# Opening routing of a two-pool expert layer: order of the comparisons, the tanh and the rank matmuls, and places handed on by choice

## The diff under test

On VectorE, the comparisons, one-hot sum and scan of pool 0 come ahead of the last steps of pool 1's norm. On ScalarE, pool 0's tanh comes ahead of pool 1's first rows. On TensorE, pool 0's rank matmuls come ahead of pool 1's first transposes. In each pool, the places are written and signalled once for each choice, and GpSimd waits for the first choice's places ahead of the first scatters and for the second's ahead of the others.

```diff
@@ scalar
             lx_copy(pools[0], h)
+        gap_tanh(pools[0])
         for j in range(4):
             normalise(pools[1], j)
-        gap_tanh(pools[0])
@@ vector, places
+                at = 0 if q.p == 2 else q.t0
                 for k in range(2):
                     link(nc.vector.tensor_tensor(plane(q, 1), plane(q, 2 + k), place.rearrange("p (e t) -> p e t", e=E),
                                                  ALU.mult))
                     link(nc.vector.tensor_reduce(per_token(q, "pf", k), turned(plane(q, 1)), AX_X, ALU.add))
-                at = 0 if q.p == 2 else q.t0
-                nc.vector.tensor_copy(r["to"][:, :, at:at + q.nt], r["pf"][:, :, 0:q.nt]).then_inc(to_done, 1)
+                    nc.vector.tensor_copy(r["to"][:, k, at:at + q.nt], per_token(q, "pf", k)).then_inc(to_done, 1)
@@ vector
         route(pools[0], 3)
-        second_norm()
         for part in (4, 5, 6):
             route(pools[0], part)
+        second_norm()
         shares(pools[0])
@@ gpsimd, scatter
-                pool.wait_ge(to_done, q.p + 1)
+                pool.wait_ge(to_done, 2 * q.p + 2)
@@ gpsimd, scatter_parts
-            pool.wait_ge(to_done, q.p + 1)
+            pool.wait_ge(to_done, 2 * q.p + 1)
...
                 pool.wait_ge(second_set, 2 * q.p + part + 1)
+                pool.wait_ge(to_done, 2 * q.p + 2)
@@ tensor
             logits(pools[0], h)
+        ranks(pools[0])
         logit_transposes(pools[1], 0)
-        ranks(pools[0])
         logit_transposes(pools[1], 1)
```

## What the kernel has to compute

```python
def _L0_ffn_ref(x, router_w, gate_w, up_w, down_w):
    scores = jnp.einsum('btd,de->bte', x, router_w).astype(jnp.float32)
    probs = jax.nn.softmax(scores, axis=-1)
    routing_weights, routing_idx = jax.lax.top_k(probs, K)
    routing_weights = routing_weights / jnp.sum(routing_weights, axis=-1, keepdims=True)
    one_hot = jax.nn.one_hot(routing_idx, E, dtype=x.dtype)
    combine = jnp.einsum('btk,btke->bte', routing_weights, one_hot)
    g = jnp.einsum('btd,edf->ebtf', x, gate_w)
    u = jnp.einsum('btd,edf->ebtf', x, up_w)
    h = jax.nn.silu(g) * u
    expert_out = jnp.einsum('ebtf,efd->ebtd', h, down_w)
    return jnp.einsum('ebtd,bte->btd', expert_out, combine)

x = x + 0.5 * _L0_ffn_ref(_layernorm(x, axis=-1), ...)
x = x + _L0_attn_ref(_layernorm(x, axis=-1), ...)
x = x + 0.5 * _L0_ffn_ref(_layernorm(x, axis=-1), ...)
```

## The kernel as it stood

| | us |
|---|---|
| median of three runs | 836.99 (836.85 to 839.14) |
| the profiled execution's own time | 838.16 |
| its span in the trace | 836.3 |
| GpSimd's scatters of pool 0 begin, end | 22.64, 33.05 |
| GpSimd's scatters of pool 1 begin, last one issued | 36.10, 66.24 |
| VectorE's wait for GpSimd's power ahead of the second norm's steps | 0.54 |
| share of the chain of waits taken by pool 0's rank matmuls, from 19.92 | 0.12 |
| granted clock of TensorE, 36.7 to 38.7 | 0.50 |
| granted clock of TensorE, 62 to 71 | 1.00 |

### Profiler output for the unedited kernel

The page is one execution under the profiler, slowest core; times in us unless marked ns, Lnnn a source line. Parts: engine busy times, 40 slices in busy tenths (PEclk is TensorE's granted clock), DMA queues, the critical chain, the costliest instruction groups (busy, mean ns, idle before and its releaser), DMA issues.

```text
span 836.3 us, 16222 instructions
## 1 busy us (share of the span) xinstructions
PE 762.2 (91%) x4584; PEld 655.8 (78%) x4584; DVE 637.7 (76%) x1839; ACT 580.6 (69%) x1534; POOL 444.5 (53%) x382
## 2 busy tenths in 40 slices
PE   3698999799999999999999999999998999999980
PEld 3586788687878888888888888889887888799870
DVE  6565675578898788889988989997879888755572
ACT  2365657787777888878878777788777676556640
POOL 1671605587565775665668546364544585003374
PEclk9799999999999999999999999999999999999995
DMA  9498962121000110000001000000000055357785
GB/s 316 129 351 256 276 191 83 64 27 25 1 1 14 14 20 8 1 14 14 1 8 20 2 1 3 1 2 2 7 2 1 20 205 168 116 158 235 202 249 173
DMA packets 52918, 70.63 MB, mean 84 GB/s; under 512 B 7264, under 2 KB 44640, under 8 KB 52448
## 3 DMA queue, kind: packets, MB, share of 16 engines
q1 hardware_dynamic: 40736, 47.54, 18.1%
q0 software_dynamic: 9216, 16.82, 8.2%
q10 hardware_dynamic: 2880, 5.24, 1.9%
HBM read 42.80 MB, written 26.77 MB: 83 GB/s over the span
## 4 chain that ended last, share of the span: by engine, by line
PE 65%; POOL 10%; issue 8%; DVE 8%; DMA 3%; ACT 2%; SPq 1%; POOLq 0%; DVEq 0%; ACTq 0%
PE ps L1700 53%; PE ps L1907 6%; POOL sb_ropeB L1645 2%; POOL sb_xf L1648 2%; PE ps L1759 2%; POOL xs L1606 1%; DVE sb_x L1482 1%; POOL sb_x L1636 1%; POOL xs L1614 1%; DMA sb_work<-xs 1%; PE ps L1773 1%; DMA sb_wF_raw<-ys,sb_pos 1%; DVE sb_prob L1455 1%; DVE sb_wF L1462 1%; PE ps L1720 1%
## 5 line engine op out<-in xcount | busy, mean ns | idle before, releaser
L1700 PE MATMUL ps<-sb_wF 128*128 128x512 f32 (+2 forms) x1056 | 260.1, 373 | 8.4 <-DVE sb_wF L1472 4.9
L1700 PEld LDWEIGHTS ps<-sb_wF 128*128 128x128 f32 x1056 | 171.4, 189 | 27.7 <-issue 5.4
L1645 POOL TENSOR_TENSOR sb_ropeB<-sb_ropeB,sb_sin 128x512 f32<-128x512 f32 x80 | 110.6, 1383 | 104.9 <-ACT sb_ropeB L1006 104.7
L1025 ACT ACTIVATE sb_prob<-sb_prob,sb_nmax 128x128 f32<-128x128 f32 (+3 forms) x256 | 142.1, 559 | 33.3 <-DVE sb_nmax L1455 32.5
L1700 PE MATMUL ps<-sb_wF,sb_wA 128*128 128x512 f32 x576 | 154.9, 404 | 3.4 <-ACT sb_ropeB L1006 2.7
L1656 POOL TENSOR_TENSOR sb_wF<-sb_xf,sb_wF 128x384 fp32r<-128x384 f32 (+1 forms) x75 | 82.2, 1105 | 115.4 <-ACT sb_wF L1018 115.2
L1482 DVE SCALAR_TENSOR_TENSOR sb_x<-ps,sb_rinv,sb_x 128x256 f32<-128x256 f32 x256 | 122.7, 479 | 20.0 <-PE ps L1700 8.8
L1034 ACT ACTIVATE sb_wF<-ps 128x512 fp32r<-128x512 f32 x160 | 95.2, 595 | 43.4 <-PE ps L1907 42.7
L1700 PEld LDWEIGHTS ps<-sb_wF,sb_wA 128*128 128x128 f32 x576 | 102.1, 188 | 29.1 <-ACT sb_ropeB L1006 10.5
L1462 DVE TENSOR_TENSOR sb_wF<-ps,sb_wF 128x512 fp32r<-128x512 f32 x160 | 109.5, 685 | 20.3 <-ACT sb_wF L1034 19.1
L1700 PE MATMUL ps<-sb_wA,sb_wF 128*128 128x256 f32 x768 | 115.4, 286 | 4.0 <-DVE sb_x L1482 3.3
(11 more groups left out here) (177 smaller groups left out, 1262.9 us busy)
## 6 DMA issues: line engine op xcount, KB each, us to landing
ys<-sb_wA_raw SPq DMA_DIRECT2D x124, 128.0 KB, 3.1
sb_wF_raw<-xs SPq DMA_DIRECT2D x44, 128.5 KB, 3.7
sb_wA_raw<-xs SPq DMA_DIRECT2D x44, 128.5 KB, 2.3
sb_work<-xs SPq DMA_DIRECT2D x36, 128.5 KB, 2.8
sb_wA_raw<-in_wattn ACTq DMA_DIRECT2D x18, 256.0 KB, 4.8
sb_wF_raw<-in_wgu SPq DMA_DIRECT2D x4, 768.0 KB, 9.6
sb_wF_raw<-in_wdn SPq DMA_DIRECT2D x4, 768.0 KB, 12.0
sb_wA_raw<-in_wgu SPq DMA_DIRECT2D x4, 768.0 KB, 7.0
```

Source lines behind the costliest of these rows:

```text
L1025: nc.scalar.activation(own, own, ACT.Exp, scale=-1.0, bias=nmax[:, k % 2, h:h + 1], accum_out=ssum[:, k % 2, h:h + 1]).then_inc(exp_done, 1)
L1645: nc.gpsimd.tensor_tensor(ropeB[:, slot], ropeB[:, slot], sin[:], ALU.mult).then_inc(rope_mul, 1)
L1700: return nc.tensor.matmul(out, lhsT, rhs, start=start, stop=stop)
```

## Forecast, written ahead of the run

The second pool's way to its scatters, from norm to 24 indirect scatters on GpSimd, was taken to set the end. +0.5 us (later norm) and -0.9 us (second choice off the path) sum to -0.4 us: 836.6 us, range 834.8 to 838.4.

## On the chip

Change in run time: -0.23%.

| | before | after |
|---|---|---|
| median of 22 runs each, us | 838.70 (836.79 to 841.18) | 836.61 (834.85 to 839.97) |
| ratio, 95% interval | | 0.9977 (0.9969 to 0.9985) |
| the profiled execution's own time, us | 838.16 | 837.76 |
| its span, us | 836.3 | 835.9 |
| first pool's scatters begin, end, us | 22.64, 33.05 | 20.05, 30.92 |

The change takes 0.23% off, 1.9 us of 838.7 (the interval is 1.3 to 2.6 us). Single executions of either kernel differ by 4 to 5 us, so the one pair of profiles, 0.4 us apart, shows where waits lie and not how large the gain is.

A forecast was written before the change was run, and what follows sets the result against it.

The forecast's parts named there:

- The second choice's steps come off the path, 0.9 us: Second pool's places: first-choice scatters no longer wait for the second choice's multiply, reduction and two gaps; -0.9 us.
- The norm is later and costs 0.5 us: VectorE: first pool's comparisons and scan ahead of the norm delay it and the second pool's first rows; about +0.5 us net.
- the 1.24 us of comparisons: VectorE: time of the first pool's comparisons and scan, 17.54 to 18.78, now ahead of the norm.
- the wait of 0.54 us: Wait for GpSimd's power, which the comparisons and scan fill, so the norm ends only about 0.6 us later.
- the 0.12 us given back: TensorE: first pool's rank matmuls leave the stretch between transposes, giving back 0.12 us.
- Off the path, the first pool gains more; its tiles start and end 2 us sooner, and TensorE's wait grows to 3.5 us: First pool's places come 1.6 and 0.5 us earlier; its work only finishes sooner, TensorE's wait growing from 1.78 us.
- The 1.78 us of wait: TensorE, out of work, waits 1.78 us for the second pool's first tile, so the second pool's scatters set the end.
- A longer wait could lower the clock: TensorE after the wait between pools: 4 us of tile work at half speed, up to 2 us, giving 838.5 us.

## Review

### Why the prediction's time held and its account did not

The forecast was 836.6 us, 0.4 us less than before, most likely within 0.3%. Measured were 836.61 us and a gain of 1.9 us (0.23%, interval 0.15 to 0.31%), since the kernel before itself had a median of 838.70 us over 22 runs, not 836.99 us over three. So a change of under 0.3% was forecast rightly, but the gain was mis-sized by a factor of nearly five, and that the time was met to 0.01 us is luck: two errors, in the time before and in the gain, cancelled.

**The main cause.** The second pool's scatters no longer wait for the second choice's places (0.99 us in the trace), and that path sets the end as long as the first pool is not late. With only this handing on by choice the kernel was 1.1 us faster (ratio 0.9987, 0.9975 to 0.9999). With the full change and the second pool's scatters held back by one power of 2.3 us on GpSimd, it was at 0.9999 of before (0.9985 to 1.0014), against 0.9977 (0.9969 to 0.9985) without the delay: 1.8 us slower. The first pool's scatters, which the change starts 2.1 to 2.6 us sooner (22.64 to 20.52 or 20.05), matter as well once they are late enough. Held back by one power, to near where they were before (22.29), they left 0.9987 (0.9974 to 1.0001), which the intervals do not tell from the full change. Held back by two powers, to 2 us later than before (24.66), they left 0.9997 (0.9983 to 1.0010), outside the interval of the full change. The handing on by choice is 1.1 us of the 1.9 us; where the other 0.8 us come from is not shown.

**"The second choice's steps come off the path, 0.9 us": right.** The handing on by choice alone, in the old order, was 1.1 us faster, and the two casts are 0.99 us apart.

**"The norm is later and costs 0.5 us": mis-sized in the traces.** By the rows it was worked out from, the 1.24 us of comparisons less the wait of 0.54 us are 0.70 us, not 0.6, and 0.58 us after the 0.12 us given back. Counted from the start of GpSimd's power, the norm's last step came 2.92 us later in the two profiles with the old order and 2.98 to 3.16 us later in the six with the new one, so it moved by 0.06 to 0.24 us. The wait that the comparisons fill was 0.54 us in the one trace read, where VectorE had first waited 0.35 us for TensorE; in the profile of the handing on by choice alone, with the old order, it was 0.98 us. The new order with one signal for both choices was at 1.0000 (0.9985 to 1.0014), which neither shows nor rules out 0.5 us.

**"Off the path, the first pool gains more; its tiles start and end 2 us sooner, and TensorE's wait grows to 3.5 us": the step that failed.** The start was 1.87 us sooner (34.87 against 36.74), though the first scatter was 2.59 us sooner, more than the 2.1 us forecast. The end was not: the last tile's transposes came at 69.88 against 69.58, and the wait between the pools was 1.48 us, not 3.5. The lead of 1.98 us at VectorE's first expert product (38.57 against 40.55) had become a lag of 0.29 us by 70.4 us. From 41 to 71 us TensorE was busy 28.48 us, against 29.81 before; what made it idle there is not shown.

The 1.78 us of wait came from one trace, and it is not a constant. In the other profiles it was 2.32 us (the new order with one signal), 1.94 us (first pool held back by one power) and 2.06 us (second pool held back), and there was none in three: with the handing on by choice alone, where TensorE had waited 1.32, 0.70 and 1.08 us for the first pool's own tiles; with the first pool held back by two powers; and with four weight loads moved ahead, where the first pool's last tile came 3.9 us late and the gain was gone (1.0000, 0.9987 to 1.0013). With the two powers the second pool's first load was issued at 71.13, as before (70.91), but TensorE reached its first tile only at 76.40 instead of 72.94. So the first pool can be the one that comes last at the border. That its lead covers such delays in the full change, and how much of the gain that is, is argued and not tested.

**"A longer wait could lower the clock": it did not happen after the change.** The wait was shorter, and the granted clock was 1.00 from 71 to 80 us. With the second pool held back, TensorE had waited 2.06 us and the clock was 0.87 from 71 to 75 and 0.76 from 75 to 80. So a part of what that delay cost may be the clock; no run separates the two.

**The transfers.** The DMA engines are busy 92 to 102% in the full change from 41 to 71 us, stretch by stretch, and the time from the issue of the last scatter to its landing was 4.61 before, 4.57 after, 5.9 with the handing on by choice alone, 4.11 with the new order and one signal, 4.76 with the first pool late by one power, 3.40 with the second pool late and 6.10 with four loads moved ahead. The page "DMA: Bandwidth & Descriptors" of the Trainium skill, section "Queues, rings and completion order", says that each engine takes its queues in turn, packet by packet. The traces fit this in that the landing varies by 2.7 us while other transfers are under way; that the taking of turns is the reason is not shown. With the second pool held back the landing took 1.21 us less than before, and so 1.96 us of a later issue became 0.80 us at TensorE.

**What stays open.** How the 1.9 us divide between the pools is not settled. The handing on by choice alone gives 1.1 us, the new order with one signal 0.0, the full change with the first pool held back by one power 1.1, each uncertain by 1.0 to 1.2 us; that the two together give more than their sum is not shown. The profiles do not show the size either: at the 46th row of VectorE's expert products, at 115 us, the full change was 0.25 us ahead of before and the six others lay between 0.81 us ahead and 0.56 us behind. The second pool's first scatter began at 36.10 before and at 35.66 to 36.64 in the kernels with the split whose second pool was not held back, so it moves by as much from one execution to the next as the split is worth. In both kernels the DMA engines are at a share of 1.12 to 1.14 from 95 to 105 us; that this stretch evens out earlier leads is argued, not tested.

### What to carry to other kernels

Where two feeds of one engine arrive within 2 us of each other, a wait seen in one trace does not tell which is the path: hold back each alone, by no more than the lead in question and then by more, and see when the gain goes. Hand on what the first consumer needs first; it cost one more small copy in each pool here and was worth 1.1 us (0.1 to 2.1). A move of transfers into a stretch with idle DMA engines can make late what is loaded in that stretch: here four loads issued near 27.5 us came with a first tile 1.6 us later than in the full change (36.49 against 34.87).

### What the runs showed of the hardware

The clock of TensorE stayed at its lower level for different times after a similar start. With the places handed on by choice alone TensorE has its old order, yet the granted clock was 0.50 from 20.8 to 22.8 us and 0.71 from 22.8 to 24.8, where the kernel before had 0.77 and 1.00, and the logits ended at 29.74 instead of 28.59 us. In the six profiles with the new order the logits ended between 29.14 and 30.05 us, the latter in the full change. So over 1 us of the second pool's start can differ without a change of TensorE's order, and one pair of profiles does not tell what the order itself costs there. A wait of 2.32 us between the pools, in the new order with one signal, left the clock at 1.00; one of 2.06 us with the second pool held back was followed by 0.87 and 0.76.
